# Turned attention of the fourth block: keys and queries for all tokens ahead of the tile loop, values two tiles ahead

## What was changed

The features stay in token order in `hT`, and the turn is made at the copy of the keys and queries out of PSUM into new buffers `kT` and `qm` for all tokens. These lie in the last 6144 columns of `big`, so the last three loads of the following layer's `w2` (1 MB each) wait for the last scores of this layer, where they had waited for the layer before. Keys and queries of all 4 pairs come ahead of the loop, with a bank each; VectorE copies the keys and the even heads' queries, ScalarE the odd heads' queries. The fourth pair's features are transposed after the second pair's queries. The values are computed two tiles ahead of the scores, in two banks and four buffers, from weights that are strided slices of `hT`. Two memsets of GpSimd signal an existing semaphore in place of their own.

```diff
-            (qm, kT, v, p_a, p_b, pT_a) = carve(work, [8 * P, 8 * P, 8 * P, 4 * P, 4 * P, 4 * P])
-            qm = qm.rearrange("p (m j a q) -> p m j a q", m=DK, j=2 * SPT, a=2)
-            kT = kT.rearrange("p (i m n) -> p i m n", i=2, m=DK)
-            v = v.rearrange("p (i x n) -> p i x n", i=2, n=2 * HD)
+            (v, sT, p_a, p_b, pT_a) = carve(work, [16 * P, 8 * P, 4 * P, 4 * P, 4 * P])
+            qm, kT = carve(big[:, 26624:], [DK * 2 * TOK, DK * TOK])
+            qm = qm.rearrange("p (m s a b) -> p m s a b", m=DK, s=SEQ, a=2)
+            kT = kT.rearrange("p (m s b) -> p m s b", m=DK, s=SEQ)
+            v = v.rearrange("p (i x n) -> p i x n", i=4, n=2 * HD)
...
+            turned = hT.rearrange("p k (b s) -> p k s b", s=SEQ)
...
-            V_BANK, QK_BANK, PV_BANK = 4, 5, 6
-            bank_qk = bank[:, QK_BANK, :].rearrange("p (m n) -> p m n", m=DK)
-            bank_v = bank[:, V_BANK, 0:2 * KV].rearrange("p (x d) -> p x d", d=HD)
+            V_BANK, K_BANK, Q_BANK, PV_BANK = 4, 5, 6, 6
+            bank_k, bank_q = (bank[:, i, :].rearrange("p (m n) -> p m n", m=DK) for i in (K_BANK, Q_BANK))
+            bank_v = [bank[:, V_BANK + i, 0:2 * KV].rearrange("p (x d) -> p x d", d=HD) for i in range(2)]
...
             def pe(eng):
-                for i in range(PAIRS):
+
+                def transposes(i):
                     eng.wait_ge(hN_ready, since(hN_ready) + 2 * i + 2)
                     for c in range(2):
                         for k in range(DK):
-                            at = (c * DK + k) * P
+                            at = (k * 2 + c) * P
                             t = eng.transpose(bank[:, i, at:at + P], staged[:, 2 * i + c, k * P:(k + 1) * P], ident)
                     t.then_inc(nT_done, 1)
-                eng.wait_ge(spread, SPREAD)
 
                 def keys(p):
+                    eng.wait_ge(hT_ready, since(hT_ready) + p + 1)
+                    if p > 0:
+                        eng.wait_ge(kT_ready, since(kT_ready) + p)
+                    for m in range(DK):
+                        for k in range(DK):
+                            t = eng.matmul(bank_k[:, m], k_rep[:, k, m * P:(m + 1) * P],
+                                           hT[:, k, 2 * p * P:(2 * p + 2) * P], start=k == 0, stop=k == DK - 1)
+                    t.then_inc(k_done, 1)
+
+                def queries(p):
                     if p > 0:
                         eng.wait_ge(qm_ready, since(qm_ready) + p)
-                    else:
-                        eng.wait_ge(hT_ready, since(hT_ready) + PAIRS)
                     for m in range(DK):
                         for k in range(DK):
-                            t = eng.matmul(bank_qk[:, m], k_rep[:, k, m * P:(m + 1) * P],
-                                           hT[:, k, 2 * p * P:(2 * p + 2) * P], start=k == 0, stop=k == DK - 1)
-                    t.then_inc(k_done, 1)
-
-                def queries(p):
-                    eng.wait_ge(kT_ready, since(kT_ready) + p + 1)
-                    for m in range(DK):
-                        for k in range(DK):
-                            t = eng.matmul(bank_qk[:, m], narrow[:, k, m * P:(m + 1) * P],
+                            t = eng.matmul(bank_q[:, m], narrow[:, k, m * P:(m + 1) * P],
                                            hT[:, k, 2 * p * P:(2 * p + 2) * P], start=k == 0, stop=k == DK - 1)
                     t.then_inc(q_done, 1)
 
                 def values(n):
-                    if n > 0:
-                        eng.wait_ge(v_out, since(v_out) + n)
+                    if n > 1:
+                        eng.wait_ge(v_out, since(v_out) + n - 1)
+                    elif n == 1:
+                        eng.wait_ge(kT_ready, since(kT_ready) + PAIRS)
                     for jh in range(2):
                         for k in range(DK):
                             for s in range(2):
                                 for par in range(2):
                                     g = 2 * s + par
-                                    at = n * P + (2 * s + jh) * SEQ
-                                    t = eng.matmul(bank[g * SEQ:(g + 1) * SEQ, V_BANK, jh * KV:(jh + 1) * KV],
-                                                   hT[:, k, at:at + SEQ], narrow[:, k, D + KV:D + 2 * KV],
+                                    t = eng.matmul(bank[g * SEQ:(g + 1) * SEQ, V_BANK + n % 2, jh * KV:(jh + 1) * KV],
+                                                   turned[:, k, n * SPT + 2 * s + jh], narrow[:, k, D + KV:D + 2 * KV],
                                                    start=k == 0, stop=k == DK - 1, skip_group_check=True)
                     t.then_inc(v_done, 1)
 
                 def scores(n):
-                    p, first = n // 2, (n % 2) * SPT
-                    eng.wait_ge(qm_ready, since(qm_ready) + p + 1)
-                    eng.wait_ge(kT_ready, since(kT_ready) + p + 1)
                     if n > 0:
                         eng.wait_ge(shifted_ready, since(shifted_ready) + n)
+                    else:
+                        eng.wait_ge(qm_ready, since(qm_ready) + PAIRS)
+                        eng.wait_ge(kT_ready, since(kT_ready) + PAIRS)
                     for r in range(HPG):
                         own_rows = slice(r * SEQ, (r + 1) * SEQ)
                         for s in range(2):
...
                         for s in range(2):
                             for r in range(HPG):
                                 own_rows = slice(r * SEQ, (r + 1) * SEQ)
-                                j = first + 2 * s + a % 2
+                                j = n * SPT + 2 * s + a % 2
                                 t = eng.matmul(bank[s * LAT:(s + 1) * LAT, r, a * SEQ:(a + 1) * SEQ],
-                                               qm[own_rows, a // 2, j].rearrange("p a q -> p (a q)"),
-                                               kT[own_rows, p % 2, a // 2, j * SEQ:(j + 1) * SEQ],
+                                               qm[own_rows, a // 2, j].rearrange("p a b -> p (a b)"),
+                                               kT[own_rows, a // 2, j],
                                                start=False, stop=True, skip_group_check=True)
                     t.then_inc(scores_done, 1)
 
...
-                for t in range(-2, TILES + 2):
-                    p, odd = t // 2, t % 2
-                    if 0 <= t < TILES:
+                for i in range(PAIRS - 1):
+                    transposes(i)
+                eng.wait_ge(spread, SPREAD)
+                for p in range(PAIRS):
+                    keys(p)
+                    queries(p)
+                    if p == 1:
+                        transposes(PAIRS - 1)
+                values(0)
+                values(1)
+                for t in range(TILES + 2):
+                    if t < TILES:
                         scores(t)
                     if t >= 2:
                         weigh(t - 2)
-                    if 0 <= p + 1 < PAIRS:
-                        if odd:
-                            queries(p + 1)
-                        else:
-                            keys(p + 1)
-                    if 0 <= t + 1 < TILES:
-                        values(t + 1)
+                    if t + 2 < TILES:
+                        values(t + 2)
...
-                for i in range(PAIRS):
+
+                def features_out(i):
                     eng.wait_ge(nT_done, since(nT_done) + i + 1)
                     for k in range(DK):
-                        t = eng.activation(
-                            hT[:, k].rearrange("p (s b) -> p b s", b=SEQS)[:, i * 8:(i + 1) * 8]
-                            .rearrange("p (c b) s -> p c b s", c=2),
-                            bank[:, i, :].rearrange("p (c k b s) -> p c k b s", c=2, k=DK, b=SPT)[:, :, k],
-                            ACT.Identity, scale=col(f"{L}_ln1_w", k), bias=col(f"{L}_ln1_b", k))
+                        t = eng.activation(hT[:, k, 2 * i * P:(2 * i + 2) * P],
+                                           bank[:, i, 2 * k * P:(2 * k + 2) * P], ACT.Identity,
+                                           scale=col(f"{L}_ln1_w", k), bias=col(f"{L}_ln1_b", k))
                     t.then_inc(hT_ready, 1)
-                eng.wait_ge(spread, SPREAD)
-
-                def keys_out(p):
-                    eng.wait_ge(k_done, since(k_done) + p + 1)
-                    if p > 1:
-                        eng.wait_ge(scores_done, since(scores_done) + 2 * p - 2)
-                    eng.activation(kT[:, p % 2], bank_qk, ACT.Copy).then_inc(kT_ready, 1)
 
                 def queries_out(p):
-                    eng.wait_ge(q_done, since(q_done) + p + 1)
-                    if p > 0:
-                        eng.wait_ge(scores_done, since(scores_done) + 2 * p)
-                    for par in range(2):
-                        t = eng.activation(qm[:, :, :, par].rearrange("p m j q -> p (m j) q"),
```

(100 more changed lines are left out.)

## The program it belongs to

```python
S_, B_, H_ = hidden_states.shape              # 32, 32, 256
ln1 = _layernorm(hidden_states, ln1_weight, ln1_bias)
qkv = jnp.einsum('sbh,oh->sbo', ln1, qkv_weight)
q = qkv[..., :q_sz].reshape(S_, B_, NUM_HEADS, HEAD_DIM)
k = qkv[..., q_sz:q_sz + kv_sz].reshape(S_, B_, NUM_KV_HEADS, HEAD_DIM)
v = qkv[..., q_sz + kv_sz:].reshape(S_, B_, NUM_KV_HEADS, HEAD_DIM)
k = jnp.repeat(k, rep, axis=2)                # rep = 4
v = jnp.repeat(v, rep, axis=2)
scores = jnp.einsum('qbhd,kbhd->bhqk', q, k) * scale
scores = jnp.where(causal, scores, jnp.asarray(-1e+30, dtype))
probs = jax.nn.softmax(scores, axis=-1)
attn_out = jnp.einsum('bhqk,kbhd->qbhd', probs, v).reshape(S_, B_, H_)
hidden_after_attn = hidden_states + jnp.einsum('sbh,oh->sbo', attn_out, proj_weight)
```

## Where the time went without the edit

| what | value |
|---|---|
| time, median of 3 runs (lowest to highest) | 1174.83 us (1172.72 to 1183.89) |
| the profiled execution: time, span | 1175.52 us, 1173.8 us |
| granted TensorE clock, mean over the span | 0.923 |
| busy over the span: PE, PEld, DVE, ACT, POOL | 87%, 69%, 54%, 40%, 20% |
| chain that ended last, by engine | PE 70%, DVE 8%, issue 6%, DMA 5%, POOL 4%, ACT 4% |

### Its profile

How to read it: one execution, slowest core, us unless ns; L and a number is a source line. 1 busy time by engine, 2 the same in 40 slices (tenths; PEclk the granted TensorE clock), 3 DMA queues, 4 the chain that set the end, 5 groups by cost and what they waited for, 6 DMA issues and landing times.

```text
span 1173.8 us, 31359 instructions
## 1 busy us (share of the span) xinstructions
PE 1022.4 (87%) x12936; PEld 806.8 (69%) x12937; DVE 628.4 (54%) x1262; ACT 467.3 (40%) x1352; POOL 234.3 (20%) x522
## 2 busy tenths in 40 slices
PE   6999999979988789999699999998999958625994
PEld 5777777667767666666477777776878746524993
DVE  3777777635666613222277777773424345632441
ACT  3655565555655401111265565562332224420110
POOL 2211211221121120000142111110000020143553
PEclk9999999987988769999799999999999978766997
DMA  7111111199102211012521111105200044002221
GB/s 205 46 39 38 47 38 44 32 272 376 36 2 74 55 50 36 27 31 64 189 69 38 47 38 43 42 20 196 93 2 2 2 151 139 3 23 86 45 49 25
DMA packets 56467, 82.50 MB, mean 70 GB/s; under 512 B 9476, under 2 KB 38047, under 8 KB 56048
## 3 DMA queue, kind: packets, MB, share of 16 engines
q1 hardware_dynamic: 49760, 69.07, 19.4%
q0 software_dynamic: 6576, 11.54, 4.0%
HBM read 69.06 MB, written 13.44 MB: 70 GB/s over the span
## 4 chain that ended last, share of the span: by engine, by line
PE 70%; DVE 8%; issue 6%; DMA 5%; POOL 4%; ACT 4%; SPq 2%; POOLq 0%; DVEq 0%; ACTq 0%
PE bank L439 10%; PE bank L451 9%; PE bank L475 5%; PE bank L1898 5%; PE bank L1608 5%; PE bank L1626 4%; PE bank L465 3%; PE bank L527 3%; DMA out<-work,L1m_token 3%; PE bank L1903 2%; PE bank L1956 2%; POOL out L2605 2%; PE bank L1035 1%; PE bank L504 1%; PE bank L407 1%
## 5 line engine op out<-in xcount | busy, mean ns | idle before, releaser
L606 ACT ACTIVATE big<-bank,softmax_max 128x257 f32<-128x257 f32 x256 | 120.0, 482 | 111.2 <-DVE softmax_max L689 111.2
L439 PE MATMUL bank<-big,xw 128*128 128x256 f32 x512 | 140.7, 399 | 1.7 <-DMA big<-in_ctxT 1.7
L451 PE MATMUL bank<-xw,big 128*128 128x256 f32 x512 | 124.0, 385 | 0.0
L695 DVE COPY big<-bank 128x512 f32<-128x512 f32 x128 | 88.5, 691 | 51.8 <-PE bank L475 51.7
L439 PEld LDWEIGHTS bank<-big,xw 128*128 128x128 f32 x512 | 89.7, 194 | 33.1 <-issue 22.8
L451 PEld LDWEIGHTS bank<-xw,big 128*128 128x128 f32 x512 | 92.6, 190 | 14.2 <-issue 2.8
L336 POOL TENSOR_TENSOR big<-big,last_masks 128x8 f32<-128x8 f32 x64 | 15.8, 246 | 332.3 <-DVE big L721 332.3
L475 PE MATMUL bank<-consts,big 128*128 128x128 f32 x512 | 80.4, 280 | 1.8 <-DVE big L695 1.2
L721 DVE TENSOR_TENSOR big<-big,softmax_inverse 128x1028 f32<-128x1028 f32 x64 | 78.6, 1229 | 2.2
L689 DVE TENSOR_REDUCE softmax_max<-bank 128x4 f32<-128x1028 f32 x64 | 78.0, 1219 | 3.0 <-PE bank L465 3.0
L475 PEld LDWEIGHTS bank<-consts,big 128*128 128x128 f32 x512 | 58.5, 140 | 28.7 <-DVE big L695 20.7
(11 more groups left out here) (333 smaller groups left out, 1953.2 us busy)
## 6 DMA issues: line engine op xcount, KB each, us to landing
big<-in_ctxT SPq DMA_DIRECT2D x64, 257.0 KB, 2.8
big<-in_L_ffn_w SPq DMA_DIRECT2D x16, 1024.0 KB, 19.0
big<-in_L_ffn_w1T SPq DMA_DIRECT2D x8, 1024.0 KB, 13.6
big<-in_L_ffn_w2T SPq DMA_DIRECT2D x8, 1024.0 KB, 12.0
work<-row_slots SPq DMA_DIRECT2D x16, 162.5 KB, 2.4
row_slots<-zeros POOLq DMA_DIRECT2D x2, 1280.0 KB, 18.9
big<-in_L_attn_Wkv SPq DMA_DIRECT2D x1, 2048.0 KB, 11.5
scratch_in<-zeros POOLq DMA_DIRECT2D x2, 960.0 KB, 8.7
```

Source lines behind the costliest of these rows:

```text
L439: t = eng.matmul(bank_k[:, m], wk[:, k, m * P:(m + 1) * P], ctxT[b % 2][:, k, 0:2 * P], start=k == 0, stop=k == DK - 1)
L451: t = eng.matmul(bank_v[:, c], ctxT[b % 2][:, k, c * P:(c + 1) * P], wv[:, k], start=k == 0, stop=k == DK - 1)
L606: t = eng.activation(probs[b % 2][:, r], bank_s[:, r], ACT.Exp, bias=neg_max[:, b % 2, r:r + 1], accum_out=row_sum[:, b % 2, r:r + 1])
L695: eng.tensor_copy(probsT[:, c], bank_pT).then_inc(pT_ready, 1)
```

## A guess before measuring

TensorE was taken to pace the attention loop, VectorE after the change. The stage ends 9.6 us earlier at best; less 2 us for copies and clock, a little under 8 us remains: 1167 us, range 1162 to 1174 us.

## Timing with the edit

About level: a run takes 0.47% less time than it did.

| what | before | after |
|---|---|---|
| time, median of 20 runs each (lowest to highest) | 1176.34 us (1172.4 to 1184.23) | 1171.3 us (1167.88 to 1178.66) |
| ratio to before, 95% interval | | 0.9953 (0.9938 to 0.9967) |
| the profiled execution: time, span | 1175.52, 1173.8 us | 1172.43, 1170.8 us |
| granted clock, mean over the span | 0.923 | 0.922 |
| VectorE adds the last tile's output of the layer before | 953.76 us | 953.38 us |

The kernel is 0.5% faster, about 5 us. The stage gives 63.11 - 58.60 = 4.5 us of that: the loop is 9.3 us shorter, and it begins 4.8 us later.

The account below looks back on a forecast made before the run.

Parts of the forecast that it names:

- Keys and queries leave the loop, and TensorE had set its pace: Attention loop: TensorE busy 9.1 to 9.4 us per two tiles, VectorE 7.26; the change removes 1.99 us of TensorE per tile.
- Credit for the values: Attention loop: the forecast took off keys and queries, 1.99 us per tile, and gave values two tiles ahead no term.
- The first scores 3.8 us later: Ahead of the loop: eight projection groups at 1.99 us, transposes and last copies end at about 972.8 us, 3.8 us later.
- VectorE becomes the limit at 3.85 us per tile, 34.5 us in all: Attention loop: TensorE keeps about 2.7 us per tile, VectorE 3.63 us, with gaps 3.85 us; loop about 34.5 us, from 47.9.
- The sum of 34.5 us: First scores to first output projection: eight VectorE periods plus the softmax's fill and drain, about 34.5 us.
- The allowance of 2 us: Attention stage: 2 us taken off the gain for strided copies and a lower clock from TensorE's gaps in the loop.
- The low clock in the start, the way to 1181 us: Ahead of the loop: eight groups at lower clock, some 1.8 us more each, lose 6 us; slower by over 1%: 0.06.
- The late weight loads cost nothing: Following layer's weights: the three late loads should land long before the experts use them; no time was charged.

## Afterwards

### Why the prediction was right on the total, and where it missed

The forecast was 1167 us, 7.8 us less; the time is 1171.3 us, 5.0 us less by the medians and 0.47% by the ratio of the runs (0.9953, 0.9938 to 0.9967). The direction is right, and 1171.3 us lies in the forecast range of 1162 to 1174 us. Several steps below missed, in both directions, so a part of that is luck.

The main cause of the 5 us is a loop (first scores to first output projection) that is 9.3 us shorter, 47.88 to 38.61 us, with 4.8 us given back because its first scores come later. Of the 9.3 us, 7.2 us come from the first two tiles, about half of that from keys and queries that left them and half from a stall and a half clock that did not come again; 3.2 us come from the five tile periods behind them, and the end of the loop is 1.2 us longer.

- **Keys and queries leave the loop, and TensorE had set its pace: right for the kernel before, but only a part of the gain.** With only the weighting's instructions fewer in the kernel before, two tiles of its loop still took 9.4 to 9.8 us (10.0 to 10.3 us without that), so TensorE's work mostly set the pace there. But a tile period fell only from 5.08 to 4.44 us, though 1.99 us of TensorE's work left four of these five periods.
- **A gain that the prediction did not see: 3.6 us in the first two tiles.** It took the kernel before's 47.9 us as it stood. These hold one stall of 2.40 us, in which TensorE waited for nothing that the profile shows, and a group of queries behind it at half clock (3.78 in place of 1.99 us). Tile 1 to tile 2 took 8.94 us, later periods with queries 5.31 and 5.41 us. The changed kernel does not have this. Nothing in the prediction argued that the stall would go, so this is luck. The stall fell into weight loads at 348 GB/s, and came again (2.47 us) in the kernel before with fewer weighting instructions, which has these loads at the same place; none of the seven kernels that load the last three later stalls in its first two tiles. So moving the loads may be the cause, but no run moved them alone.
- **Credit for the values: missed.** The prediction put the whole gain on keys and queries. With the values put back to one tile ahead, one bank and two buffers, and all else as in the changed kernel, the loop took 42.05 us, 3.4 us more, since TensorE waited 5.0 us for ScalarE's copies of the values. The rest of the change shortens the loop by 5.8 us and delays its start by 4.7 us. These 5.8 us are all in the first two tiles and none of them in the steady ones; the five periods behind them took 26.42 us, where the kernel before took 25.41 us.
- **The first scores 3.8 us later: mis-sized.** They come 4.8 us later. The copies that turn take 1.03 to 1.12 us, and two of them, one behind the other, hold up the next queries. With contiguous copies (0.69 to 0.75 us) the first scores came 2.8 us earlier.
- **VectorE becomes the limit at 3.85 us per tile, 34.5 us in all: this step failed.** The loop took 38.61 us, and a period 4.44 us. TensorE's clock fell to 0.50 in it, and TensorE stalled six times, 4.0 us in all, at every 127th or 128th matmul. Where one stall follows directly on another, their ends are 3.3 to 4.0 us apart in the changed kernel and in four variants of it, whether TensorE had worked for 1.9 or 3.0 us in between. That is a supply of 256 instructions in about 3.6 us, while a tile needs 352. The kernel before already had 4.3 us of such stalls, also about 128 matmuls or a multiple of that apart, and the prediction had no term for them. With contiguous weights for the values TensorE had 1.0 us less to do in the loop, and the loop got 1.9 us longer, with 3.0 us more of stalls and a lower clock from 974 to 982 us. With 64 instructions fewer per tile a period took 3.89 us, with VectorE busy for 94% of it.
- **The sum of 34.5 us: not right even where VectorE is the limit.** Eight periods of 3.85 us leave 3.7 us for filling and draining. In the kernel before, the last tile's scores already lay 9.9 us ahead of the output projection, which is 2.4 us more than one period and 3.7 us; in the changed kernel it is 11.1 us. The first two tiles, which carry no softmax of an earlier tile, took 5.4 us and not 7.7 us. So the loop of 34.8 us with fewer instructions meets the forecast number because these two errors cancel.
- **The allowance of 2 us** for copies and clock was too small: the loop missed by 4.1 us and the start by 1.0 us.
- **The low clock in the start, the way to 1181 us: did not happen.** All eight groups of keys and queries ran at a granted clock of 1.00. They follow the transposes without a gap, where the kernel before had idle times of 3.95 and 1.51 us ahead of the first keys; these took 1.89 us where they had taken 3.75 us.
- **The late weight loads cost nothing: no sign against it.** The last is issued at 1005 us, all eight land within 16.3 us, and the chain of waits holds no wait for them.

What stays open is how the time between the forecast and the measured period (3.85 and 4.44 us) divides between clock and supply. Extra matmuls held the clock at 1.00 and the loop took 39.8 us, but they filled TensorE beyond VectorE's pace. Sixteen tiny matmuls per tile, which put back only the instruction count, brought 39.5 us, but the clock fell to 0.50 with them. What is shown is that the stalls are there at either clock and at the same places of the program; that the lower clock takes the slack which would hide them is argued only. Why a block of 256 instructions takes 3.5 to 4 us was not tried.

### What to carry to other kernels

Count TensorE's instructions, not only its busy time: a loop of small matmuls needs a weight load for each, and here a loop that wanted more than about 70 instructions per us (256 in 3.6 us) did not reach the next engine's pace when TensorE's work was taken out. Stalls marked "issue" at every 127th or 128th matmul are the sign, and what helped here was fewer matmuls (a loop of 34.8 us in place of 38.6 us), not cheaper ones (40.6 us). Look for such stalls in the trace before, and ahead of a forecast split the loop into its first tiles, its steady periods and its end: here each had its own limit, and most of the gain lay in the first two tiles. When large matmuls are moved out of a loop, look at what clock the small ones left behind will run. Do not credit a part of a change with what it is worth only beside the others: the values' bank and two buffers are worth 3.4 us with keys and queries out of the loop, but in the kernel before TensorE waited only once, 1.1 us, for a copy of the values.

### What was not expected of the hardware

- TensorE's instructions come in blocks of 256, one in 3.3 to 4.0 us in this loop (about 64 to 77 per us), with the DMA engines nearly idle (2% busy). In the changed kernel about four blocks go by at 3.1 us each before the first stall (973.37 to 985.48 us); with contiguous copies of keys and queries it is two. With the DMA engines at 348 GB/s the kernel before had the longest such stall, 2.40 us.
- The granted clock fell from 1.00 to 0.50 in a stretch in which TensorE was busy for 6.0 of 8 us with gaps of 0.6 to 0.75 us, and stayed there while TensorE was busy for 6.6 to 6.9 of 8 us; with 16 tiny matmuls per tile added it was 0.50 with TensorE busy for 7.8 of 8 us; with the weighting in 16 matmuls per tile it stayed at 1.00 with TensorE busy for 5.7 to 6.2 of 8 us.
- A copy of 128x512 from PSUM to SBUF takes 0.69 to 0.75 us contiguous and 1.03 to 1.12 us with a stride of 128 or 256 bytes between the elements written. Weight loads of the values' matmuls, 128x32, have a median of 118 ns contiguous and 195 ns with a stride of 128 bytes (the shortest 106 and 141 ns).
